# A decoder in one kernel: the router's choice split 3 and 5 sequences, experts' weights in four buffers, and self attention's turns in another order

## What was changed

The gate's two choices take 3 and 5 sequences instead of 4 and 4, and the first one comes a step earlier. The experts' weights get four buffers in place of two, and their loops are unrolled. In the middle block the squares of step 8 move ahead, and eight matmuls whose result nobody reads (`fill`) are gone. In self attention the heads are turned ahead of the fourth key tile, the second half of the next sequence's rows behind it, and half of the row additions move from head 14 to head 0 of the next sequence. In masked attention the maximum of the fourth tile comes ahead of the outputs.

```diff
 # self attention, TensorE (ScalarE and VectorE follow the same order)
                         if h == TURN_ROWS and more:
-                            for d in range(DC):
-                                turn_rows(d, bank_of["rows", d])
+                            turn_rows(0, bank_of["rows", 0])
                         key_tile(h, 2)
+                        if h in TURN and h != TURN_ROWS and (h > 1 or finish):
+                            turn_heads(TURN[h], bank_of["turn", h])
                         key_tile(h, 3)
+                        if h == TURN_ROWS and more:
+                            turn_rows(1, bank_of["rows", 1])
...
-                        if h in TURN and (h > 1 or finish):
+                        if h == TURN_ROWS:
                             turn_heads(TURN[h], bank_of["turn", h])
 # self attention, VectorE
-                        if finish and h in (13, 14):
-                            add_to_rows(b - 1, ((0, 1), (2, 3))[h - 13])
+                        if finish and h == 13:
+                            add_to_rows(b - 1, (0, 1))
+                        if b >= 2 and h == 0:
+                            add_to_rows(b - 2, (2, 3))
 # gate
-    E, K, HALVES = 8, 2, 2
-    HALF = NT // HALVES
+    E, K = 8, 2
+    SEQUENCES = (3, B - 3)
+    TILES = tuple(TT * n for n in SEQUENCES)
...
-    CHOICE = B // gate.HALVES - 1 + GATES
+    CHOICE = gate.SEQUENCES[0] - 1 + GATES
 # middle, GpSimd
-                pool.wait_ge(u_made, B // gate.HALVES)
+                pool.wait_ge(u_made, gate.SEQUENCES[0])
 # middle, TensorE
-                fill(5)
...
-                fill(3)
 # middle, ScalarE
+                    if b == B:
+                        square(b - ROOTS)
...
-                    if 0 <= b - ROOTS and b <= B:
+                    if 0 <= b - ROOTS and b < B:
                         square(b - ROOTS)
 # experts
+            BUFFERS = 4
+            AHEAD = BUFFERS - 1
...
-                    magnitudes(0)
-                    with act.Fori(0, E // 2 - 1) as pair:
-                        for j in range(2):
-                            magnitudes((j + 1) % 2)
-                            turned_out(pair * 2 + j)
-                    magnitudes(1)
-                    turned_out(E - 2)
-                    turned_out(E - 1)
+                    for e in range(AHEAD):
+                        magnitudes(e)
+                    for e in range(E):
+                        if e + AHEAD < E:
+                            magnitudes(e + AHEAD)
+                        turned_out(e)
 # masked attention, VectorE
-                        if t + 2 < TT or more:
-                            take_scores(b, t + 2) if t + 2 < TT else take_scores(b + 1, t - 2)
-                            if t < 3:
-                                maximum(t)
-                        if t == 3:
-                            outputs()
-                            if more:
-                                maximum(t)
-                            add_x(b, t - 1)
-                        elif t == 1:
+                        if t + 2 < TT:
+                            maximum(b, t + 2)
+                        elif more:
+                            maximum(b + 1, t - 2)
+                        if t == 1:
```

More of the change, by code:

```diff
@@ L615, in batch @@
                         if h == TURN_ROWS and more:
[L616 to L619, removed]
+                            rows_out(0, bank_of["rows", 0])
+                        powers(h, 2)
+                        if h == TURN_ROWS and more:
+                            rows_out(1, bank_of["rows", 1])
+                        if h in TURN and h != TURN_ROWS and (h > 1 or finish):
+                            heads_out(TURN[h], bank_of["turn", h])
+                        powers(h, 3)
                         if finish and h - 2 in PROJ_B:
                             centre(PROJ_B[h - 2])
-                        if h in TURN and (h > 1 or finish):
+                        if h == TURN_ROWS:
                             heads_out(TURN[h], bank_of["turn", h])
@@ L765, in batch @@
                         if h == TURN_ROWS and more:
-                            for d in range(DC):
-                                rows_rest(d, bank_of["rows", d])
+                            rows_rest(0, bank_of["rows", 0])
                         rest(h)
+                        if h == TURN_ROWS and more:
+                            rows_rest(1, bank_of["rows", 1])
                         if h or finish:
@@ L1046, in __init__ @@
         self.logits = sb("logits", [P, NT, E])
[L1047 to L1051, removed]
+        self.probs, self.hot, self.before = (sb(n, [P, T, E]) for n in ("probs", "hot", "before"))
+        self.place = self.probs
+        self.kept = [sb(f"kept{i}", [P, T, E]) for i in range(K)]
+        self.kept16 = sb("kept16", [P, T, E], BF16)
+        self.best, self.best_at, self.best_no = sb("best", [P, T, 8]), sb("best_at", [P, T, 8], U32), sb("best_no", [P, T, K])
+        self.top, self.sums, self.ones_col = (sb(n, [P, T]) for n in ("top", "sums", "ones_col"))
         self.counting, self.number, self.base = sb("counting", [P, E], I32), sb("number", [P, E]), sb("base", [P, E])
-        self.carry = sb("carry", [P, self.HALVES + 1, E])
+        self.carry = sb("carry", [P, len(self.TILES) + 1, E])
         self.upto, self.all16 = sb("upto", [P, P], BF16), sb("all16", [P, P], BF16)
@@ L1135, in slots @@
     def slots(self, dve, h, bank, bank_free=None):
-        nc, ps, N, E, HALF = self.core.nc, self.core.ps, self.HALF * self.E, self.E, self.HALF
-        place, before, hot = self.place, self.before, self.hot
+        nc, ps, E, n = self.core.nc, self.core.ps, self.E, self.TILES[h]
+        N = n * E
+        place, before, hot, sums = (x[:, 0:n] for x in (self.place, self.before, self.hot, self.sums))
         dve.wait_ge(self.counts_full, 1)
@@ L1173, in send @@
         pool.sem_inc(self.slots_made, -1)
-        for t in range(h * self.HALF, (h + 1) * self.HALF):
+        tiles = self.tiles(h)
+        for t in range(tiles.start, tiles.stop):
             for i in range(self.K):
@@ L1611, in _ @@
                         take(bank_of["counts",])
-                        gate.count(pe, bank_of["counts",])
+                        gate.count(pe, 0, bank_of["counts",])
                     if b < B:
@@ L2178, in _, with magnitudes @@
                 def _(act):
[L2179 to L2181 removed]
+                    gate.power(act, REST)
+                    def magnitudes(e):
+                        j = e % BUFFERS
                         act.wait_ge(w_loaded[j], 32)
@@ L2230, in turn @@
                                 at = OC * D + m * I + c * P
[L2231 removed]
+                                last = nc.tensor.transpose(ps16(TURNED + DC)[:, c * D + m * P:c * D + (m + 1) * P], w3[:, at:at + P], ident16[:])
                         last.then_inc(w_turned, 1)
                         pe.drain().then_inc(w3_used, 1)
[L2235 to L2244 removed]
+                    pe.wait_ge(gate.kept_made, 1)
+                    pe.sem_inc(gate.kept_made, -1)
+                    gate.count(pe, REST, COUNTS)
+                    for e in range(AHEAD):
+                        total(e)
+                    for e in range(E):
+                        if e + AHEAD < E:
+                            total(e + AHEAD)
+                        turn(e)
                     pe.wait_ge(w_out, 3)
@@ new lines, in _ @@
+                    gate.less_maximum(dve, REST)
+                    gate.choose(dve, REST)
+                    gate.slots(dve, REST, COUNTS)
+                    for e in range(E):
+                        j = e % BUFFERS
+                        dve.wait_ge(w_total, 1)
+                        dve.sem_inc(w_total, -1)
+                        mean = w_mean[:, e, :]
+                        for i, n in enumerate((O * D, D * I)):
+                            nc.vector.tensor_scalar(mean[:, i:i + 1], ps[:, j, i:i + 1], 1.0 / n, 1e-5, ALU.mult, ALU.max)
+                        dve.drain()
+                        nc.vector.tensor_scalar(half_w[:], mean, 0.5, None, ALU.mult)
+                        nc.vector.tensor_scalar(minus_half_w[:], mean, -0.5, None, ALU.mult)
+                        dve.drain()
+                        parts = ((0, up[j], slice(0, W_UP)), (1, down[j], slice(W_UP, W_ALL)))
+                        flat = lambda w: w.rearrange("p c n -> p (c n)")
+                        for i, w, part in parts:
+                            nc.vector.tensor_scalar(below[:, part], flat(w), minus_half_w[:, i:i + 1], None, ALU.is_lt)
+                        dve.drain()
+                        if e:
@@ L3003, in _ @@
                 dve.drain()
-                for t in range(2):
-                    take_scores(0, t)
-                    maximum(t)
+                maximum(0, 0)
+                maximum(0, 1)
                 routes.add(dve, 1)
```

180 lines of the change are left out of this document (76 added, 104 removed).

## The computation

```python
# layer 0
q, k, v = heads(x @ w_q), heads(x @ w_k), heads(x @ w_v)        # 16 heads of 64
attn = softmax(einsum('bnqd,bnkd->bnqk', q, k) * 64 ** -0.5)
y = merge(einsum('bnqk,bnkd->bnqd', attn, v)) @ w_proj + b_proj + x
y = (y - mean) * rsqrt(var + 1e-6) * gamma + beta
# ... cross attention on 64 keys, then one pair of matmuls (W1, W2) per sequence
# layer 1: mixture of experts, E = 8, K = 2
p = softmax(bitlinear(rmsnorm(x), gate_w))                      # over 8 experts
share, expert = top_k(p, 2)                                     # a row goes to two experts, 768 places each
out = sum(share * (bitlinear(silu(g) * h)))                     # weights rounded to -1, 0, 1 times their mean
# ... masked cross attention, then a quantised pair of matmuls
```

## The kernel as it stood

| what | value |
|---|---|
| time, median of 3 | 2229.98 us (2229.59 to 2230.06) |
| profiled execution | 2226.52 us, span 2224.8 us |
| TensorE busy | 1687.8 us, 76% |
| VectorE busy | 1540.0 us, 69% |
| ScalarE busy | 1447.7 us, 65% |
| GpSimd busy | 755.0 us, 34% |
| indirect sends, 64 | 78.5 us busy, mean 1227 ns |

### One profiled run, no edit

One profiled execution on the slowest core, in us unless ns is written; L12 is line 12 of the kernel. 1 busy time (PEld: TensorE's weight loads), 2 busy tenths in 40 slices (PEclk: granted clock), 3 DMA queues, 4 the chain that ended last, 5 costly groups with the idle time before them and its releaser, 6 DMA issues. The chain is left out here.

```text
span 2224.8 us, 43358 instructions
## 1 busy us (share of the span) xinstructions
PE 1687.8 (76%) x13348; PEld 1073.9 (48%) x13348; DVE 1540.0 (69%) x3296; ACT 1447.7 (65%) x2314; POOL 755.0 (34%) x733
## 2 busy tenths in 40 slices
PE   3789899898989999898599887013345479888577
PEld 1455555555555555555467664012122246666323
DVE  6877777777777777777443667355788477786775
ACT  2888889798888979888235676335456334443845
POOL 0534545455454545546100000454000355553000
PEclk9999999999999999999678798555677689898799
DMA  6223222222222222222222220144111410331002
GB/s 191 54 52 67 56 62 63 55 57 62 56 63 54 65 53 66 53 66 51 72 112 77 76 77 1 55 137 161 64 38 38 133 34 24 38 36 21 1 10 67
DMA packets 173816, 139.94 MB, mean 63 GB/s; under 512 B 83794, under 2 KB 155399, under 8 KB 173366
## 3 DMA queue, kind: packets, MB, share of 16 engines
q1 hardware_dynamic: 166710, 122.78, 20.7%
q0 software_dynamic: 6912, 14.71, 3.4%
HBM read 61.92 MB, written 20.97 MB: 37 GB/s over the span
## 5 line engine op out<-in xcount | busy, mean ns | idle before, releaser
L577 ACT ACTIVATE a_p_hi<-ps,a_probs_up,a_s_scale 128x512 f16<-128x512 f32 x512 | 397.7, 777 | 54.8 <-ACTq L575 54.3
L689 DVE TENSOR_REDUCE a_top<-ps 128x2 f32<-128x1024 f32 x256 | 313.2, 1224 | 132.3 <-DVEq L688 132.3
L578 ACT ACTIVATE a_probs<-ps,a_probs_up,a_s_scale 128x512 f32<-128x512 f32 x512 | 398.4, 778 | 0.0
L917 POOL TENSOR_TENSOR a_p_lo<-a_probs,a_p_hi 128x1024 f16<-128x1024 f32 x128 | 277.8, 2171 | 209.6 <-POOLq L916 169.1
L905 POOL TENSOR_TENSOR a_ops<-a_ident_down,a_top 64x256 f16<-64x256 f32 x256 | 158.9, 621 | 341.2 <-POOLq L900 332.7
L698 DVE TENSOR_TENSOR a_p_lo<-a_probs,a_p_hi 128x1024 f16<-128x1024 f32 x128 | 182.7, 1427 | 41.1 <-DVEq L697 41.1
L441 PE MATMUL ps<-a_ops 128*128 128x512 f16 x512 | 195.6, 382 | 17.6 <-PEq L439 17.6
L460 PE MATMUL ps<-a_v_hi,a_p_hi 128*128 128x65 f16 x2048 | 205.9, 197 | 2.1 <-PEq L455 1.9
L463 PE MATMUL ps<-a_v_lo,a_p_hi 128*128 128x64 f16 x2048 | 205.9, 195 | 0.0
L464 PE MATMUL ps<-a_v_hi,a_p_lo 128*128 128x65 f16 x2048 | 205.8, 196 | 0.0
L460 PEld LDWEIGHTS ps<-a_v_hi,a_p_hi 128*128 128x128 f16 x2048 | 191.4, 99 | 22.7 <-issue 10.4
(11 more groups left out here) (499 smaller groups left out, 3713.4 us busy)
## 6 DMA issues: line engine op xcount, KB each, us to landing
a_ops<-a_qk SPq DMA_DIRECT2D x384, 128.0 KB, 2.3
f_w<-in_L_ffn_W_dram SPq DMA_DIRECT2D x16, 1024.0 KB, 7.5
a_qd<-a_qk SPq DMA_DIRECT2D x128, 64.0 KB, 2.2
g_stage<-in_L_attn_gp_w_dram SPq DMA_DIRECT2D x8, 1024.0 KB
X<-in_x_dram SPq DMA_DIRECT2D x8, 512.0 KB, 9.9
expert_in<-f_outT SPq DMA_DIRECT2D x8, 512.0 KB
g_stage<-in_L_attn_dp_w_dram SPq DMA_DIRECT2D x8, 512.0 KB
e_x_in<-expert_in SPq DMA_DIRECT2D x8, 512.0 KB, 4.3
```

The costliest lines, as they stand in the source:

```text
L577: nc.scalar.activation(p_hi[:, h % 2, k, :], scores, ACT.Exp, bias=probs_up[:], scale=s_scale[:])
L578: nc.scalar.activation(probs[:, h % 2, k, :], scores, ACT.Exp, bias=probs_up[:], scale=s_scale[:]).then_inc(st_taken, 1)
L689: nc.vector.tensor_reduce(top[:, c % 2, 2 * pair:2 * pair + 2], ps[:, ROW:ROW + 2, :], AX.X, ALU.max).then_inc(row_taken, 1)
L917: nc.gpsimd.tensor_tensor(p_lo[:, h % 2, 2:KT, :], probs[:, h % 2, 2:KT, :], p_hi[:, h % 2, 2:KT, :], ALU.subtract).then_inc(p_made_pool, 1)
```

## Timing with the edit

The edit saved 2.6% of the run time.

The time after is 2171.03 us, median of four runs (2169.0 to 2171.83), against 2229.78 us (2227.11 to 2230.06) before: a ratio of 0.9738, 95% interval 0.9721 to 0.9755.

The account below looks back on a forecast made before the run. The prediction took GpSimd's sends to end the middle and experts' blocks, and TensorE to be nearly full in self attention. From 2230 us it took 30 for the sends and 6 for self attention: 2194 us, range 2177 to 2210.

Parts of the forecast that it names:

- the two terms outside the gate: Self attention was given 6 us less; masked attention's reordered maximum was counted as nothing, with some microseconds of doubt.
- the sends end both blocks: Middle and experts' blocks: GpSimd's sends set both ends, 24 from about 1394 to 1429 us, then 40; 30 us less.
- rightly given nothing of their own: Experts' block: with four buffers VectorE would end near 1506 us, but 40 sends end near 1517 us, setting the end.
- the 7 us: Experts' block: with four buffers a weight takes VectorE about 7 us with small operations, instead of 9 us.
- The other engines should end by then: End of the middle block: other engines finish with the 24 sends, since choice, slots and the squares' wait leave the last steps.
- some 5 us for TensorE's wait for the choice: Middle block: the slots come later by some 5 us, as TensorE waits for the choice within a full step.
- 14 us, of which I count 6: Self attention: TensorE's 2.0 us wait a batch for the second row chunk's bank, over seven batches; 6 us credited.
- a step that the prediction left out as doubt: Masked attention: the reordered maximum was counted as nothing, with some microseconds of doubt.
- The row additions and the fills: Row sums in self attention and the removed fills were counted as nothing, with some microseconds of doubt.

## Afterwards

### Why the prediction was wrong

It forecast 2194 us, 36 us less, and the time was 2171.03 us, 58.8 us less. The main cause of what was measured is waiting that went, in three places: the experts' rows are sent a step earlier, so that the middle block no longer stands for them (VectorE's idle time in front of the next block fell from 30.74 to 4.58 us); self attention became 20.7 us shorter, by earlier turns of heads and rows; and masked attention 8.9 us by the place of one maximum. By marks in the two traces the gain of 55.8 us is 20.7 in self attention, 26.4 to the end of the experts' weights, and 8.9 in masked attention, with 0.2 us less in the rest. What failed are the two terms outside the gate: 6 us for self attention and nothing for masked attention.

**The gate and the experts' weights: the mechanism right, the size in part luck.** The prediction said that the sends end both blocks, that 24 of them would run from about 1394 to 1429 us before self attention's gain, and that the experts' block would then last about 90 us, because 40 sends follow: 30 us in all. With the 20.7 us by which everything began earlier added back, the 24 sends ran from 1394.4 to 1426.3 us, 1.33 us each (the forecast had divided the whole 45 us up to the next block by 32, which gave it 1.4; the sends before took 1.28); the 40 took 1.79 us each (1.75 expected) and ended after the last weight. The sum was 26.4 us in this pair of profiles. Over more profiles the middle block took 340 to 352 us before and 317 to 331 after, with TensorE's granted clock on different courses, 22 us apart by the means, and the experts' block was 3.9 us longer; so by the means this part gave 18 us, and the 30 us were too many rather than too few. With the halves of 4 sequences back in the new kernel the time was 2184.61 us, so the split is worth 7 to 14 us there, by which of the two measurements of the new kernel it is put beside. The four buffers were rightly given nothing of their own beside the split: the block lasted 95.1 us with two and 93.3 with four. But the 7 us at which the prediction let the weights follow each other were 8.3, since VectorE, which no longer waits for loads, waits 12.6 us in all for TensorE to have turned the weight before; it cost nothing here, because the sends end later.

**The split does not give this alone.** "The other engines should end by then" was true only of the whole change. With the split alone the middle block fell by 18.2 us, from 351.8 to 333.6, and ended with the gate's last steps, because VectorE stood 9.03 us for squares of ScalarE that came late. The change moves these ahead. With the squares alone put back in the new kernel the experts' block began 10.8 us behind the last of the 24 sends instead of 3.1; its time, 2176.63 us, lies between the two measurements of the new kernel and does not show it. The prediction allowed some 5 us for TensorE's wait for the choice within a full step; it was 6.73 us, and the product behind it took 2.5 us longer.

**Self attention: the step that failed, by size and by a missing term.** The prediction saw TensorE's wait of 2.0 us a sequence for the bank of the second row chunk (half of the next sequence's rows), "14 us, of which I count 6". The chunk moved alone took 6.1 us from that wait, as counted, but made self attention 10.0 us shorter (time 2208.37 against 2220.40 us); ScalarE's wait for the turned rows fell by 8.5 us as well. For the turned heads it had no term at all, though they were named in the change. Moved alone they made self attention 12.4 us shorter (time 2207.73 against 2220.40 us): before, ScalarE came 60 times to copy heads that TensorE turned only behind the values and projections, 22.8 us of waiting, and 9 times with them ahead of the fourth key tile, 11.2 us. Both waits stood in the trace before; the prediction read the waits of two sequences, in which ScalarE waited 16 times and 3.8 us in all for the heads, took the one that fitted the row chunk, and priced that one alone.

**Masked attention: counted as nothing, and 8.9 us.** It is a step that the prediction left out as doubt. With the fourth tile's maximum alone put ahead of the outputs, the stretch from the first to the last fetch of the experts' results went from 284.4 to 274.0 us, and the time from 2227.42 to 2216.76 us; the addition to x alone put ahead of them gave nothing (2230.27 us). By the means of eight profiles with the old place of the maximum and nine with the new one it is 7.5 us. With the maximum first, TensorE's waits ahead of turning the next sequence's rows fell from 24.1 to 11.5 us, while those for the outputs rose from 9.9 to 16.8; all its idle time in the stretch fell by 6.8 us, and its busy time, with as many records, by 4.2, at a granted clock of 0.91 instead of 0.89. That the place of the waits set the clock stays an argument.

**The row additions and the fills: rightly counted as nothing.** The row additions moved alone gave a ratio of 1.0012 (0.9984 to 1.0040), and on the kernel before the squares and fills together 0.9994 (0.9970 to 1.0018).

**The size of the measured gain itself.** Beside more runs of both kernels it was 51.4 us (2177.86 against 2229.29 us, ratio 0.9769, 0.9749 to 0.9790). The kernel before had the same median both times; the new kernel's was 6.8 us longer the second time. In the middle block of the kernel before, the same code up to the gate's last rows took between 309 and 321 us in eight profiles, with TensorE's granted clock on different courses, so differences of several us between executions are of that kind. Even the smaller gain is more than the 36 us that were forecast, but its 2177.86 us lies just inside the range (2177 to 2210 us).

### What to carry to other kernels

Where engines follow a fixed order, ask of every job which engine takes its result and where in its own order that engine stands; a small job put behind a long one on TensorE costs the reader's wait each time round, here about 0.24 us some sixty times and 2.0 us seven times. Read the waits of the whole stage and price every moved line by them, the ones without a story too: here some 12 and 8 us lay in two lines that had been given nothing. When work is moved earlier, look at what it now stalls: the choice moved into a full step held TensorE for 6.73 us, and putting only its counting matmuls behind the step's other work took the time to 2165.20 us, against 2171.03 and 2177.86 us in the two measurements of the new kernel.

### What the runs showed of the hardware

A send that GpSimd issues beside VectorE's passes over the weights waits for the end of the pass that is running. Timeline of VectorE and GpSimd after:

```profile
1477.15 1.95 DVE L2286 TENSOR_SCALAR g_below<-g_stage,g_minus_half_w 128x2048 bf16<-128x2048 f32 x2
1477.37 1.92 POOL L1196 DMA_INDIRECT expert_in<-gate_u,m_slot  x1 [0.30 <-issue]
1479.46 3.55 DVE L2292 SCALAR_TENSOR_TENSOR g_w<-g_stage,g_half_w,g_below 128x2048 bf16<-128x2048 f32 x2 [0.36 <-DVEq L2290]
1479.59 3.07 POOL L1196 DMA_INDIRECT expert_in<-gate_u,m_slot  x1 [0.30 <-issue]
1482.96 0.97 POOL L1196 DMA_INDIRECT expert_in<-gate_u,m_slot  x1 [0.30 <-issue]
```

The wide pass of the first pair takes 1.287 us and ends at 1478.44; the send ends 0.85 us later. The wide pass of the second takes 2.353 us and ends at 1481.81; that send too ends 0.85 us later. An undisturbed send takes 0.97 us. So a send that begins beside a pass gets nearly all of its work done behind it, and the 40 sends cost 1.79 us each instead of the 1.28 us at which undisturbed ones follow each other. The Trainium skill, page "SBUF — State Buffer", section "SBUF: two separate sides", says that a DMA issued by GpSimd can't write its descriptors while VectorE holds the port that the two share in a two-port mode. The trace agrees in so far as sends wait for the end of both kinds of pass; the mode and the descriptors no run here shows.

The granted clock takes different courses through the same instructions. In one profile of the middle block three windows of 25 us had 0.84, 0.82 and 0.73 of the full clock, in another 1.00, 1.00 and 0.97, and the block to the gate's last rows took 321 or 310 us. So here a difference of up to 12 us between two single profiles of that block says nothing of a change unless the clock stands beside it.

Behind the stall of 6.73 us TensorE's granted clock was 0.59, near the lower of its two levels (1.2 of 2.4 GHz), and the next product took 6.12 us; where nothing stalled it was 1.00, and the same product took 3.64 us. So this stall cost its own length and 2.5 us more.
